# Two reciprocal square roots of a layer normalisation in one GpSimd pow

## The edit

For the attention's normalisation both denominators are made first, then one pow over 128x8 takes the two slots 0 and 4 of `sc` to the slots 1 and 7. The exponent tile is widened to fit, and the count of GpSimd's own semaphore goes from six to five for each block.

```diff
--- before.py
+++ after.py
@@ -66,7 +66,7 @@
         decay = sb("decay", [P, 1])
         start_bias = sb("start_bias", [P, GATES])
         ident = sb("ident", [P, P])
-        minus_half = sb("minus_half", [P, NT])
+        minus_half = sb("minus_half", [P, 2, NT])
         bn = sb("bn", [P, 3, 2, NT, 6])
         mv = sb("mv", [P, 3, 2, NT, 2])
         sc = sb("sc", [P, 3, 2, 8, NT])
@@ -311,22 +311,26 @@
                 mean, var = mv[:, ln, par, tiles, 0], mv[:, ln, par, tiles, 1]
                 q = [sc[:, ln, par, i, tiles] for i in range(8)]
                 wait(pool, used, t - 1)
-                before = (6 if ln == 1 else 3) * t
+                before = (5 if ln == 1 else 3) * t
                 by, plus = (1.0 + EPS, EPS * EPS) if ln == 1 else (1.0, EPS)
                 g_e.tensor_scalar(q[0], var, by, plus, ALU.mult, ALU.add).then_inc(s(own), 1)
+                if ln == 1:
+                    g_e.tensor_scalar(q[4], var, 1.0, EPS, ALU.mult, ALU.add).then_inc(s(own), 1)
                 g_e.tensor_scalar(q[2], mean, -1.0, 0.0, ALU.mult, ALU.add).then_inc(s(own), 1)
-                wait(pool, own, before + 2)
-                g_e.tensor_tensor(q[1], q[0], minus_half[:, tiles], ALU.pow).then_inc(s(own), 1)
-                wait(pool, own, before + 3)
+                if ln == 1:
+                    wait(pool, own, before + 3)
+                    g_e.tensor_tensor(sc[:, ln, par, 1:8:6], sc[:, ln, par, 0:8:4], minus_half[:],
+                                      ALU.pow).then_inc(s(own), 1)
+                    wait(pool, own, before + 4)
+                else:
+                    wait(pool, own, before + 2)
+                    g_e.tensor_tensor(q[1], q[0], minus_half[:, 0, tiles], ALU.pow).then_inc(s(own), 1)
+                    wait(pool, own, before + 3)
                 g_e.tensor_tensor(q[3], q[2], q[1], ALU.mult).then_inc(s(done), 1)
                 if ln == 1:
-                    g_e.tensor_scalar(q[4], var, 1.0, EPS, ALU.mult, ALU.add).then_inc(s(own), 1)
-                    wait(pool, own, before + 4)
-                    g_e.tensor_tensor(q[7], q[4], minus_half[:], ALU.pow).then_inc(s(own), 1)
-                    wait(pool, own, before + 5)
                     g_e.tensor_tensor(q[6], q[2], q[7], ALU.mult).then_inc(s(own), 1)
                     g_e.tensor_scalar(q[5], q[7], 1.0, 1.0, ALU.mult, ALU.add).then_inc(s("sc1b"), 1)
-                    wait(pool, own, before + 6)
+                    wait(pool, own, before + 5)
 
             def sc0(t, par):
                 if t >= T:
```

## The computation

```python
x = x + 0.5 * ffn(layernorm(x))      # c = f*c + i*g over t; h = tanh(x@wo.T + c_final@uo.T + bo)
x = x + attn(layernorm(x))           # attn normalises its input once more:
    xn = _layernorm(x, ln_w, ln_b)
    prev = pad(xn[:, :-1])
    k, v, r = ...                    # xn and prev mixed, then times Wk, Wv, Wr
    S = decay * S + k * v            # along the row axis
    out = x + sigmoid(r) * (S @ Wo.T)
x = x + 0.5 * ffn(layernorm(x))
```

## The kernel as it stood

| | before |
|---|---|
| median of three runs | 179.0 us (178.68 to 180.72) |
| profiled execution: its time, its span | 180.51 us, 178.7 us |
| TensorE busy | 163.4 us (91%) |
| VectorE busy | 135.6 us (76%) |
| ScalarE busy | 112.0 us (63%) |
| GpSimd busy | 111.1 us (62%) |
| 128x4 pows of line 319, 23 of them | 25.6 us |
| 128x4 pows of line 325, 8 of them | 8.5 us |
| chain that ended last | PE 50%, DVE 21%, POOL 12%, issue 8%, ACT 4% |

### Profiler output for the unedited kernel

One profiled execution on the slowest core, in us unless ns is written; L12 is line 12 of the kernel. 1 busy time (PEld: TensorE's weight loads), 2 busy tenths in 40 slices (PEclk: granted clock), 3 DMA queues, 4 the chain that ended last, 5 costly groups with the idle time before them and its releaser, 6 DMA issues.

```text
span 178.7 us, 2916 instructions
## 1 busy us (share of the span) xinstructions
PE 163.4 (91%) x869; PEld 129.2 (72%) x869; DVE 135.6 (76%) x381; ACT 112.0 (63%) x229; POOL 111.1 (62%) x203
## 2 busy tenths in 40 slices
PE   6599999999968989989999999999999998879992
PEld 3297998899865758666878778688686875567781
DVE  2986899979984937667996979969797696825354
ACT  3568898886543456677769668586694834614550
POOL 1757699964540498898978979789798170620000
PEclk9958999999999999999999999999999999999999
DMA  5930000000000000000000000000000000000066
GB/s 183 338 126 2 4 2 2 0 4 0 0 0 2 0 4 0 0 0 0 2 4 0 0 2 2 4 0 0 0 0 0 4 2 0 2 0 0 4 235 235
DMA packets 2896, 5.18 MB, mean 29 GB/s; under 512 B 448, under 2 KB 448, under 8 KB 2880
## 3 DMA queue, kind: packets, MB, share of 16 engines
q1 hardware_dynamic: 2592, 4.72, 7.3%
q10 hardware_dynamic: 288, 0.27, 0.4%
HBM read 2.89 MB, written 2.10 MB: 28 GB/s over the span
## 4 chain that ended last, share of the span: by engine, by line
PE 50%; DVE 21%; POOL 12%; issue 8%; ACT 4%; DMA 2%; DVEq 0%; POOLq 0%; ACTq 0%
PE bank L692 12%; PE bank L694 11%; PE bank L693 11%; PE bank L698 9%; PE bank L866 5%; POOL sc L319 5%; DVE fc L525 3%; POOL ig L371 3%; DVE c L551 2%; DVE c_lo L559 2%; DVE s_sb L640 2%; DVE bn L444 2%; DMA X<-x 2%; POOL sc L317 1%; DVE c_hi L556 1%
## 5 line engine op out<-in xcount | busy, mean ns | idle before, releaser
L692 PE MATMUL bank<-x_hi,wx_hi 128*128 128x256 f32 (+1 forms) x88 | 32.6, 370 | 1.0 <-DVE x_lo L653 0.7
L164 ACT ACTIVATE y_rows<-X,sc 128x128 f32<-128x128 f32 x56 | 23.6, 486 | 14.7 <-POOL sc L321 14.7
L693 PE MATMUL bank<-x_hi,wx_lo 128*128 128x256 f32 (+1 forms) x88 | 30.0, 340 | 0.0
L694 PE MATMUL bank<-x_lo,wx_hi 128*128 128x256 f32 (+1 forms) x88 | 29.9, 340 | 0.0
L319 POOL TENSOR_TENSOR sc<-sc,minus_half 128x4 f32<-128x4 f32 (+1 forms) x25 | 27.2, 1089 | 2.1
L692 PE MATMUL bank<-c_hi,wc_hi 128*128 128x256 f32 (+1 forms) x71 | 25.1, 353 | 3.0 <-DVE c_lo L559 3.0
L694 PE MATMUL bank<-c_lo,wc_hi 128*128 128x256 f32 (+1 forms) x71 | 23.1, 326 | 0.0
L693 PE MATMUL bank<-c_hi,wc_lo 128*128 128x256 f32 (+1 forms) x71 | 23.1, 325 | 0.0
L207 ACT ACTIVATE gate<-bank,v_cols 128x256 f32<-128x256 f32 x42 | 16.9, 474 | 7.4 <-PE bank L694 7.3
L387 POOL TENSOR_SCALAR res<-x,sc 128x128 f32<-128x128 f32 x32 | 20.9, 666 | 0.4 <-POOL sc L328 0.4
L692 PEld LDWEIGHTS bank<-x_hi,wx_hi 128*128 128x128 f32 x88 | 17.4, 198 | 4.5 <-DVE x_lo L653 1.7
(11 more groups left out here) (97 smaller groups left out, 367.1 us busy)
## 6 DMA issues: line engine op xcount, KB each, us to landing
X<-x SPq DMA_DIRECT2D x8, 256.0 KB, 5.5
out<-X SPq DMA_DIRECT2D x8, 256.0 KB, 2.0
w_t<-weights SPq DMA_DIRECT2D x2, 256.0 KB, 4.9
w_t<-weights ACTq DMA_DIRECT2D x1, 256.0 KB, 3.8
v_cols<-vectors ACTq DMA_DIRECT2D x1, 5.5 KB, 3.2
```

What stands on the lines that cost most here:

```text
L164: i = sc_e.activation(dst[:, n], src[:, n], ACT.Identity, scale=sc[:, ln, par, scale_at, n:n + 1], bias=sc[:, ln, par, bias_at, n:n + 1])
L692: t_e.matmul(dst, w_hi, r_hi, start=start, stop=False)
L693: t_e.matmul(dst, w_lo, r_hi, start=False, stop=False)
L694: return t_e.matmul(dst, w_hi, r_lo, start=False, stop=stop)
```

## Measured

Run time went up by 0.53%.

| | before | after |
|---|---|---|
| median of 20 runs | 179.06 us (178.67 to 180.72) | 179.91 us (179.55 to 181.18) |
| fastest run | 178.67 us | 179.55 us |
| span of the profiled execution | 178.7 us | 177.9 us |
| GpSimd busy in it | 111.1 us | 108.8 us |

The ratio is 1.0053, with a 95% interval of 1.0032 to 1.0074: the kernel became slower, by 0.85 us between the medians.

What follows compares the result with a forecast made beforehand. The prediction took TensorE's matmuls to bound the attention stage, with GpSimd on the path only at its beginning. It summed 179.0 + 0.9 (late first scalars) - 0.3 (earlier gate product) = 179.6 us, range 178.5 to 180.6 us.

Steps and rivals of the forecast that it cites:

- the give-back: Gate product directly following the scalars on GpSimd: starts earlier as GpSimd is freed 0.48 us per block; only 0.3 us counted.
- The cost of the wide pow: GpSimd's 128x8 pow: base of 0.40 us plus about 0.15 us for each column, estimated at 1.62 us.
- The delay of the first scalars: First row block: scalars wait for the second denominator (0.28 us) and 0.61 us more of pow, 0.89 us later.
- That this delay reaches the end: First row block's path: delay paid once, +0.9 us, since TensorE has little idle time afterwards to take it up.
- That TensorE sets the end and GpSimd counts only where the stage begins: Attention stage: the chain of waits is nearly all matmuls, with GpSimd on it only at the stage's beginning.
- That later blocks don't pay for their late scalars: Row blocks after the first: scalars are made most of a slot ahead, so their delay is hidden.
- The strongest way to the other side: Attention: later idle time absorbs TensorE's first-block wait, and 0.48 us comes off in one or two slots, giving 178.4 us.

## Looking back

### Why the prediction was right about the loss, and wrong about the give-back

The main cause: the wide pow makes the first row block's first scalars 0.90 us later, and they stand on a path without slack, since the first block has no earlier slot in which its scalars could be made. With the wide pow in that block alone the kernel took 179.83 us against 179.01 us before; with it in the last five of the eight blocks alone 179.01 us. Stretches are taken below from the first residual sum, the VectorE operation whose result the first block's normalisation works on, as executions differ ahead of it.

- **The cost of the wide pow.** The prediction took a base of 0.40 us and 0.15 us for each column from the pows of 128x2 and 128x4, and so 1.62 us for 128x8. It took 1.64 us. Right.
- **The delay of the first scalars.** Predicted 0.89 us, of which 0.28 us from making the second denominator first and 0.61 us from the width. Measured 0.90 us, as 0.28 and 0.63 us, each with its half of the change alone. Right.
- **That this delay reaches the end.** The prediction said +0.9 us, once. TensorE's transposes of the first block, which wait for the normalised rows, start 0.89 us later, and the last sums of the kernel 0.83 us later. Right, slightly oversized; where the last 0.06 us or so goes is open, and two traces that run the same instructions up to there differ by as much. The prediction misread one row on this path: it had the high part of the scaled copy release TensorE's next transposes, at 65.16 us, but these transpose `H`, and the row names ScalarE's `H` as what released them. The delay gets there all the same, as ScalarE makes that `H` right behind the scaled copy: the transposes start 7.06 us after the first residual sum before, and 7.90 us in the kernel after.
- **That TensorE sets the end and GpSimd counts only where the stage begins.** Mostly right. Of the chain of waits before, from the first residual sum to the last sums, matmuls hold about 73% and VectorE 15%. GpSimd is on that list only at 153 us, with the scalars of the last block's last normalisation, a pow of 1.41 us among them, which the change doesn't touch. Where the stage begins the list shows matmuls, though the weight load of the first block's transposes waited 0.39 us for the rows that are normalised with GpSimd's scalars.
- **That later blocks don't pay for their late scalars.** With two pows kept for the first three blocks and the wide one for the other five, the time stayed at 179.01 us. Blocks 1 and 2 add nothing either: with the wide pow in all blocks the stretch from the first residual sum to the last ones is 116.94 us, with it in the first block alone 116.96 us. Right.
- **The give-back of 0.3 us.** This is the step that failed. The prediction took the gate product at 85.72 us, which followed the scalars on GpSimd without idle time, for work that GpSimd held up, and counted 0.3 us of the 0.48 us that the wide pow frees. The measured give-back is zero. Where the wide pow ran in later blocks alone, GpSimd stood idle for 0.89 us until ScalarE's gates arrived, and the product started 0.06 us sooner than before. ScalarE's gates set its start before as well: in the traces the second of the two gates that it multiplies ends 0.15 us before the product starts, both where GpSimd had no idle time and where it had waited 0.89 us. In the four later slots in which this product follows the scalars that margin is 0.14 us in the kernels before and after alike. The scalars had merely ended at nearly the same moment as the gates arrived.

So the sum came out at 179.6 us where 179.91 us was measured: the loss was well sized, at 179.9 us by itself, and the credit against it did not exist. The strongest way to the other side, that TensorE's later idle time would absorb the wait, did not happen either: the 0.83 us was still there at the last sums.

### What to carry to other kernels

Merging two small operations into one wider one makes the first of the two results late, by the work put ahead of it and by the extra width. Ask which result has the earlier consumer, and look at the first pass through a pipeline by itself: there the producer isn't a slot ahead, and a delay that costs nothing in every later pass is paid in full. And an operation that starts without idle time is held up by its engine only if its other inputs were there earlier; look up when they arrived before counting a gain.

### What the runs showed that was not expected

Some small operations of GpSimd took longer where VectorE worked beside them. In the kernel after, the 128x4 operations of lines 318 and 319 take 0.19 us each for the first block, but for the second block, beside two operations of VectorE, 0.33 and 0.64 us. GpSimd's timeline:

```profile
63.95 0.33 POOL L318 TENSOR_SCALAR sc<-mv 128x4 f32<-128x4 f32 x1
64.36 0.64 POOL L319 TENSOR_SCALAR sc<-mv 128x4 f32<-128x4 f32 x1
```

VectorE's timeline of the same stretch:

```profile
63.80 0.43 DVE L600 CAST a_hi<-a 128x512 fp32r<-128x512 f32 x1 [1.83 <-ACT a L237]
64.26 0.69 DVE L589 TENSOR_TENSOR a_lo<-a,a_hi 128x512 fp32r<-128x512 f32 x1
```

The stretched operations end at 64.28 and 65.00 us, within 0.05 us of the ends of VectorE's, at 64.23 and 64.95 us. The Trainium skill, SBUF — State Buffer, section Who interferes with whom, says that a VectorE instruction with two SBUF inputs, or in a two-port mode, and a GpSimd instruction that reads SBUF hold the shared ports one at a time, so that the second waits for the first to end. The second pair of rows agrees with that, as `a_lo` is made from two inputs in SBUF; for the first pair it would take a cast in a two-port mode, which no row here shows, and no run isolated either.
